# A bias added by small matmuls into PSUM instead of by additions on VectorE

**Trace summary.** How to read it: one execution, slowest core, us unless ns; L and a number is a source line. 1 busy time by engine, 2 the same in 40 slices (tenths; PEclk the granted TensorE clock), 3 DMA queues, 4 the chain that set the end, 5 groups by cost and what they waited for, 6 DMA issues and landing times.

```text
span 350.8 us, 8925 instructions
## 1 busy us (share of the span) xinstructions
PE 326.1 (93%) x2912; PEld 311.3 (89%) x2912; DVE 285.9 (81%) x1150; ACT 195.4 (56%) x433; POOL 249.6 (71%) x250
## 2 busy tenths in 40 slices
PE   8899777999999999999998999999989999998880
PEld 8888666999999999999998999999989999998780
DVE  3899997888898989898897989798979896752586
ACT  3789813656657574747564656566555747442210
POOL 5687635368788878888888788887887888787300
PEclk9999999999999999999999999999999999999996
DMA  7997642599787778787877787887868777843597
GB/s 213 375 379 253 152 111 71 220 316 265 175 232 160 216 185 207 187 203 175 204 203 164 198 203 191 185 203 171 225 141 233 177 202 158 239 57 32 143 355 238
DMA packets 57054, 70.29 MB, mean 200 GB/s; under 512 B 11952, under 2 KB 44976, under 8 KB 57008
## 3 DMA queue, kind: packets, MB, share of 16 engines
q1 hardware_dynamic: 39536, 55.55, 51.0%
q0 software_dynamic: 15360, 13.12, 23.6%
q10 hardware_dynamic: 2112, 1.05, 1.0%
HBM read 54.26 MB, written 15.43 MB: 199 GB/s over the span
## 4 chain that ended last, share of the span: by engine, by line
PE 68%; DVE 15%; DMA 6%; issue 5%; ACT 3%; POOL 3%; DVEq 0%
PE bank L1269 24%; PE bank L1279 10%; PE bank L1204 8%; PE bank L1213 6%; DMA gath<-xng,idx_g 5%; PE bank L1314 3%; PE bank L1288 3%; PE bank L1351 2%; PE bank L1320 2%; PE bank L1243 1%; PE bank L1149 1%; PE bank L1335 1%; PE bank L1327 1%; POOL acc L493 1%; DVE ohm L826 1%
## 5 line engine op out<-in xcount | busy, mean ns | idle before, releaser
L493 POOL DMA_INDIRECT acc<-ys,idx_g x64 | 102.1, 1595 | 29.8 <-issue 14.5
L1269 PE MATMUL bank<-xe,ew 128*128 128x160 f32 x768 | 116.3, 301 | 0.4 <-ACT xe L587 0.4
L1269 PEld LDWEIGHTS bank<-xe,ew 128*128 128x128 f32 x768 | 107.4, 190 | 1.5 <-ACT xe L587 0.6
L474 POOL DMA_INDIRECT gath<-xng,idx_g x80 | 83.1, 1038 | 29.7 <-issue 20.4
L560 ACT ACTIVATE si<-bank 128x480 f32<-128x480 f32 (+1 forms) x96 | 52.1, 543 | 64.3 <-PE bank L1269 36.1
L1279 PE MATMUL bank<-ew,ac 128*128 128x128 f32 x384 | 53.4, 275 | 0.4 <-issue 0.4
L1279 PEld LDWEIGHTS bank<-ew,ac 128*128 128x128 f32 x384 | 49.5, 192 | 1.6 <-issue 0.8
L1204 PE MATMUL bank<-xT,shw 128*128 128x128 f32 x384 | 48.7, 276 | 0.1
L749 DVE TENSOR_TENSOR ac<-si,bank 128x480 f32<-128x480 f32 x64 | 41.5, 649 | 7.8 <-ACT si L560 5.1
L1204 PEld LDWEIGHTS bank<-xT,shw 128*128 128x128 f32 x384 | 45.6, 192 | 0.5 <-ACT si L560 0.3
L1213 PE MATMUL bank<-shw,acs 128*128 128x128 f32 x192 | 27.8, 281 | 6.2 <-DVE acs L740 3.9
(11 more groups left out here) (156 smaller groups left out, 602.3 us busy)
## 6 DMA issues: line engine op xcount, KB each, us to landing
ew<-in_expert_w SPq DMA_DIRECT2D x64, 384.0 KB, 3.3
ew<-in_expert_w SPq DMA_DIRECT2D x64, 192.0 KB, 3.3
ew<-acc SPq DMA_DIRECT2D x8, 512.0 KB, 7.1
x_sb<-in_x SPq DMA_DIRECT2D x8, 256.0 KB, 6.4
xng<-xn SPq DMA_DIRECT2D x8, 256.0 KB, 4.0
acc<-zeros SPq DMA_DIRECT2D x4, 512.0 KB, 4.6
acc<-betas SPq DMA_DIRECT2D x4, 512.0 KB, 2.9
gath<-xng,idx_g POOLq DMA_INDIRECT x80, 3.6
```

What stands on the lines that cost most here:

```text
L474: pool.indirect_dma_start(out=gath[:, p, m, :], out_offset=None, in_=xng, in_offset=bass.IndirectOffsetOnAxis(ap=idx_g[:, g % 4, m:m + 1], ...
L493: pool.indirect_dma_start(out=acc[adds_to[g, m]], out_offset=bass.IndirectOffsetOnAxis(ap=idx, axis=0), in_=src, in_offset=None, compute_o ...
L1269: last = pe.matmul(h_view(n, half_ + 1, CAP)[:, c, :], ew[p][m][:, k * P:(k + 1) * P], xe[:, p, m, :], start=True, stop=True)
```

**Starting point.**

| what | value |
|---|---|
| time of the profiled execution | 352.73 us |
| its span in the profile | 350.8 us |
| TensorE (PE) busy | 326.1 us, 93% |
| VectorE (DVE) busy | 285.9 us, 81% |
| GpSimd (POOL) busy | 249.6 us, 71% |
| ScalarE (ACT) busy | 195.4 us, 56% |
| chain that ended last | PE 68%, DVE 15%, DMA 6%, issue 5% |
| `offset`, line 965, DVE, 16 times | median 361 ns; the first 412 ns, at 55.6 us |
| `attention_y`, line 972, DVE, 16 times | median 424 ns |
| `out_projection`, line 1351, PE, 64 records | median 275 ns each, overlapping |

**Task.**

```python
xn = layernorm(x)                                  # x: 16 batches x 256 tokens x 128
# attention with linear features, per batch
q = elu((xn @ Wq + bq) @ Wq2 + bq2) + 1            # k likewise, v without elu; 16 heads of 8
S = einsum('bhld,bhle->bhde', k, q)
out = einsum('bhmd,bhde->bhme', v, S) / (sum(q * k) + 1e-6)
y = xn + out @ Wo + bo                             # bo: the bias of this change
attn = gamma * (y - mean(y)) * rsqrt(var(y) + 1e-3) + beta
# 64 experts, 8 per token, capacity 160, and one shared expert (SwiGLU, hidden 384)
ffn = shared(xn) + sum(gate * expert(xn))
return x + attn + ffn
```

**Modification.** Once, in the routing stage, GpSimd builds two bf16 tiles: `bo3` holds the bias in row 0 rounded to bf16, in row 32 the rounding's remainder and in row 64 the remainder of that; `pick` has ones in rows 0, 32 and 64 and zeros elsewhere. Per tile TensorE first multiplies `pick` by `bo3` into the bank, which gives the bias in every row, and then adds the projection to it. `offset` and its semaphore are gone, and `attention_y` waits for the store of the tiles itself.

```diff
         bo_b, gamma_b, beta_b = (vpack[:, k * D:(k + 1) * D] for k in range(2, 5))
         brep = sb("brep", [P, 2, P])
         wqkv = sb("wqkv", [P, 3 * D])
+        bo3, pick = sb("bo3", [P, D], bf16), sb("pick", [P, P], bf16)
         bqk1 = sb("bqk1", [P, 2 * D])
         bvc = sb("bvc", [P, 1])
         shw = sb("shw", [P, 9 * P])
...
             ("diag_ready", "bounds_done", "first_within_full", "cum0_done", "first_qk_full", "first_qk_done"))
         jb_done, hot_step, table_step, cnt_step, idx_ready = (sem(n) for n in
             ("jb_done", "hot_step", "table_step", "positions_counted", "idx_ready"))
-        past_done = sem("past_done")
+        past_done, bo_step = sem("past_done"), sem("bias_rows")
         small_done, v_ready = sem("small_copied"), sem("rest_tokens")
 
         x_full, x_done, a_full, a_done, q_full, q_done, v_full, v_done, y_full, y_done = (sem(n) for n in
...
                 t = RB * r + RB - 1
                 pool.wait_ge(nb_ready, r + 1)
                 pool.tensor_scalar(xn[:, t, :], x_sb[:, t, :], rstd[:, t:t + 1], nb[:, t:t + 1], ALU.mult, ALU.add).then_inc(xp_ready, 1)
+            def bias_rows():
+                pool.wait_ge(s_vec, 16)
+                pool.tensor_copy(bo3[:, :], bo_b).then_inc(bo_step, 1)
+                pool.tensor_tensor(yg[:, 1, :], ident[:, 0:1].to_broadcast([P, P]), ident[:, 32:33].to_broadcast([P, P]), ALU.add).then_inc(bo_step, 1)
+                pool.wait_ge(bo_step, 2)
+                pool.tensor_tensor(yg[:, 0, :], bo_b, bo3[:, :], ALU.subtract).then_inc(bo_step, 1)
+                pool.tensor_tensor(pick[:, :], yg[:, 1, :], ident[:, 64:65].to_broadcast([P, P]), ALU.add).then_inc(bo_step, 1)
+                pool.wait_ge(bo_step, 4)
+                pool.tensor_copy(bo3[32:64, :], yg[32:64, 0, :]).then_inc(bo_step, 1)
+                pool.wait_ge(bo_step, 5)
+                pool.tensor_copy(bo3[64:128, :], yg[64:128, 0, :]).then_inc(bo_step, 1)
+                pool.wait_ge(bo_step, 6)
+                pool.tensor_tensor(yg[64:128, 1, :], yg[64:128, 0, :], bo3[64:128, :], ALU.subtract).then_inc(bo_step, 1)
+                pool.wait_ge(bo_step, 7)
+                pool.tensor_copy(bo3[64:128, :], yg[64:128, 1, :]).then_inc(bo_step, 1)
+                pool.wait_ge(bo_step, 8)
 
             def clear(k):
                 n = NT * (P + 1) // 3
...
             less_max(2)
             gates(0)
             less_max(3)
+            bias_rows()
             gates(1)
             less_max(4)
             gates(2)
...
                                   rq[:, :, :].rearrange("p j h -> p (j h)").unsqueeze(2).to_broadcast([P, TB * H, DH]),
                                   ALU.mult).then_inc(q_done, 1)
 
-            def offset(a):
-                n = slice(TB * a, TB * a + TB)
-                dve.wait_ge(s_vec, 16)
-                dve.wait_ge(xn_out[(TB * a + TB - 1) // RB], 16)
-                dve.wait_ge(x_full, x_at['rows', (TB * a + TB - 1) // RB] + 1)
-                dve.tensor_tensor(xn[:, n, :], xn[:, n, :], bo_b.unsqueeze(1).to_broadcast([P, TB, D]), ALU.add).then_inc(xb_ready, 1)
             def attention_y(a):
 
                 n = slice(TB * a, TB * a + TB)
                 dve.wait_ge(q_full, q_at['project', a] + 1)
-                dve.wait_ge(xb_ready, a + 1)
+                dve.wait_ge(xn_out[(TB * a + TB - 1) // RB], 16)
                 dve.tensor_tensor(xn[:, n, :], AQ[:, 0:TB * D].rearrange("p (j n) -> p j n", j=TB), xn[:, n, :], ALU.add).then_inc(q_done, 1)
 
             def attention_stats(a):
...
             attention_scale(0)
             table_compare(1)
             table_tokens(1)
-            offset(0)
             shared_mul(6)
             shared_add(5)
             shared_mul(7)
...
                     finish(g - PAIR)
                 if a < B:
                     qk_inverse(a)
-                    offset(a)
                 expert_mul(g, 2)
                 if a < B:
                     heads(a)
...
 
                 pe.wait_ge(v_done, v_at['out T', a] + 1)
                 pe.wait_ge(q_done, q_at['project', a])
+                if a == 0:
+                    pe.wait_ge(bo_step, 8)
                 for j in range(TB):
-                    last = pe.matmul(AQ[:, j * D:(j + 1) * D], oT_s[:, j * P:(j + 1) * P], wo_s, start=True, stop=True)
+                    pe.matmul(AQ[:, j * D:(j + 1) * D], pick[:, :], bo3[:, :], start=True, stop=False)
+                    last = pe.matmul(AQ[:, j * D:(j + 1) * D], oT_s[:, j * P:(j + 1) * P], wo_s, start=False, stop=True)
                 last.then_inc(q_full, 1)
```

More of the change, by code:

```diff
@@ L207, in block_kernel @@
         brep_done, fold_done = sem("brep_done"), sem("fold_done")
-        stat_d, aggr_d, var_ready, rstd_ready, nb_ready, xn_ready, xp_ready, xb_ready = (sem(n) for n in
-            ("stat_d", "aggregated", "var_ready", "rstd_ready", "nb_ready", "xn_ready", "xn_by_pool", "xb_ready"))
+        stat_d, aggr_d, var_ready, rstd_ready, nb_ready, xn_ready, xp_ready = (sem(n) for n in
+            ("stat_d", "aggregated", "var_ready", "rstd_ready", "nb_ready", "xn_ready", "xn_by_pool"))
         top_ready, left_ready, mask_ready = sem("top_ready"), sem("left_ready"), sem("mask_ready")
```

**Outcome.** Change in run time: +0.64%.

The changed kernel takes 355.26 us, the median of six runs (354.23 to 355.87), against 352.88 us for the kernel before (352.28 to 353.6): 2.4 us more by the medians. The ratio is 1.0064, 95% interval 1.0044 to 1.0085, which makes 2.3 us. The profiled execution took 355.68 us with a span of 353.8 us; before it was 352.73 us and 350.8 us.

The account below looks back on a forecast made before the run. The prediction took TensorE, the matmul engine, to set the pace in the steady part. It summed 353.05 + 1.76 (added matmuls) - 0.41 (first addition saved) + 0.3 (routing delay) = 354.7 us, range 353.2 to 356.6.

Parts of the forecast that it names:

- I allow 0.3 us at the end of routing, which about cancels the saved 0.41 us: Before the loop: late gates add 0.3 us; removing VectorE's first bias addition, near 55.6 us, saves 0.41 us.
- directly on the path ... 32 x 55 ns gives 1.76 us: On TensorE, two small half-precision matmuls per batch, 32 in all, each lengthen the chain by 55 ns: 1.76 us.
- alternating the two types costs nothing more: On TensorE, switching between half-precision bias matmuls and the fp32 projection was assumed to add nothing beyond 55 ns per matmul.
- VectorE's 5.8 us count for almost nothing: In the loop, removing sixteen 361 ns additions from VectorE, which has slack, gains almost nothing; only the first counts, 0.41 us.
- The way to a faster kernel that the forecast allowed for: Hidden TensorE stalls behind VectorE shrink by more than the added matmuls cost: 351.8 us; faster by over 0.3%: chance 0.08.

**Why the forecast met the number with a wrong account.**

The forecast was 354.7 us, slower by over 0.3% with a chance of 0.68; measured were 355.26 us. Direction and size hold, but by luck: the sum counted 1.76 us for the added matmuls, which cost nothing in the loop, and for all that comes ahead of the loop 0.3 us of delay less 0.41 us saved, where the first expert matmul came 2.15 us late in net. The two errors, 1.8 us too much and 2.3 us too little, are of opposite sign and nearly the same size.

**The main cause of the slower time lies before the loop, in the block of eight GpSimd instructions that builds the bias rows.** With the block alone moved behind the last gate product, all small matmuls kept, the kernel took 352.65 us beside 352.39 us for the kernel before (ratio 1.0009, interval 0.9992 to 1.0026), where the change as made has 1.0064. Put between two routing steps, the block holds the first gate product behind it back by 2.2 us. SyncE sends the store of the last counts, which the tables of positions need, only after the gate stores, at 46.48 us in place of 44.59; the counts come back later, and TensorE waits 1.65 us for them. With the counts stored ahead of the last gates the first expert matmul came at 59.82 us in place of 61.31, against 59.16 in the kernel before.

**Failed step: "I allow 0.3 us at the end of routing, which about cancels the saved 0.41 us".** The forecast gave the block 3.6 us and let the gates end 2.1 to 2.7 us late; the block took 3.1 us, the first product behind the block started 2.16 us late, and the last ended 1.14 us late. It named the stores and the last counts as ways on, but took the 5.48 us that GpSimd idles ahead of the first gather as the slack. Most of the delay did not pass there: the net shift of the first expert matmul was 2.15 us, of which 1.5 go by SyncE's queue order. Part of the rest shows as VectorE's 512-wide fp16 product ahead of the tables taking 1.09 us, from 44.24 us on, while GpSimd multiplied gates up to 44.79; in the kernel before it took 0.68 us with GpSimd idle. The Trainium skill, GPSIMD Engine Reference, section 8 (Key points), says that GpSimd shares its SBUF interfaces with VectorE and contends with instructions that have two SBUF inputs; this product has two, and the trace agrees with these 1.09 and 0.68 us.

**Failed step: "directly on the path ... 32 x 55 ns gives 1.76 us".** The matmuls were on an engine that is nearly always busy, but they did not lengthen the loop. From the first to the last output projection both kernels take 248.1 us. In the loop of the kernel before, TensorE's weight loads waited 3.5 us for gathers (2.6 us by the matmul records, which overlap), and after the change not at all. GpSimd issues gathers and scatters there one after another: from 130 to 300 us it is busy for 139.64 us, and nearly all the rest goes in pauses of 0.3 us ahead of a gather or scatter. That this stream set the length of the loop as closely as TensorE did is read from the trace; no run makes the stream faster. Nor is its pace fixed: a gather took GpSimd 1046 ns on average before, 1022 after and 1007 with the block moved, and why is not shown. Leaving the small matmuls out, with the block kept, gained nothing (355.78 us, ratio 1.0097); making three in place of one, with the block moved, lengthened the loop to 251.5 us and the kernel to 356.81 us, so the first ones had used up the slack that hid them.

**Failed step: "alternating the two types costs nothing more".** It doubles the price. One small matmul ahead of an fp32 projection adds 0.11 us, 55 ns for itself and 55 ns in the projection, 3.5 us over 32 of them. In the loop that is 15 x 0.23 = 3.4 us, about the 3.5 us that the weight loads had waited for gathers. The kernel before showed such a price: twelve fp32 records of the expert matmul took 1.74 us right behind fp16 matmuls and 1.63 us behind fp32 ones. The Trainium skill, TensorE: Matmul & The Clock Gate, sections LDWEIGHTS (loading the stationary operand) and Weight-path perf modes, gives a weight load as the columns divided by 1.2 in ns and keeps the fast load from fp32; by an estimate from that page the fp32 load of 128 columns takes 107 ns, 52 ns more than the 55 ns matmul it could hide behind. The trace agrees with the size, a delay of 55 ns. Its records of the loads last 192 ns for fp32 and 97 to 100 ns for bf16, but they overlap, so their length is not the spacing; no run here separates the load from other costs of the change of type.

**Right: VectorE's 5.8 us count for almost nothing.** Without the sixteen additions and with nothing in their place the kernel took 352.25 us, ratio 0.9988, interval 0.9973 to 1.0004. The first addition, in the stretch that VectorE leads, was worth 0.34 us at the first expert matmul, near the 0.41 us of the forecast. The way to a faster kernel that the forecast allowed for, TensorE stalled behind VectorE in stalls that the records hide, would have shown there as a gain, and did not.

**What to carry to other kernels.**

Follow a delayed step through every queue with a fixed order, and not only to the next operation of its own engine: here 5.5 us of idle time ahead of a gather hid that a store further back in SyncE's queue had no such slack. An engine that shows 98% to 100% busy can still have a partner at the same limit, and work added to it is free up to the partner's pace and costs in full beyond it; the waits that remain on the busy engine, few as they are, tell how much. One-off preparation belongs where its engine's idle time is longest and nothing behind it is ordered after it.

**What the runs showed of the hardware.**

A bf16 matmul of 128x128x128 costs 55 ns in a row of its kind and 110 ns ahead of an fp32 one, since the fp32 pair behind it takes 0.28 us in place of 0.225; the delay falls on the second record of the pair.

GpSimd and VectorE slow each other when their work overlaps. VectorE's 512-wide fp16 product takes 1.09 us beside GpSimd's gate products and 0.68 us alone. Two of the block's GpSimd operations of 128 x 128 take 0.43 and 0.40 us where the change put them, and 0.76 and 0.84 us, at 44.50 and 45.22 us, behind the last gate product, beside VectorE's products of 44.09 to 45.81 us.

Overlapping matmul records make PE's waits look short: four waits for gathers count 2.6 us by the matmuls and 3.5 us by the weight loads.
